# A two-layer graph network on one core: the node work at the end of each layer, cut finer and moved beside the last groups

## The chip, the cores and the metric

The kernel runs on one core of a Trainium2 chip. The metric is the time of one execution on the device in microseconds (us). Three runs of the kernel before took 2262.81, 2264.29 and 2265.05 us; their median is 2264.29 us.

The engines are named as in the profile: PE (TensorE, with PEld for its weight loads), DVE (VectorE), ACT (ScalarE), POOL (GpSimd) and SP (SyncE, which here only issues DMAs).

## The reference

There are 6250 nodes with 128 features and 106250 edges (two directions of 50000 random pairs, and a loop on each node), sorted by destination. Two layers follow one another; cut to what matters:

```
# layer 1: messages weighted by a small network of the edge length
h = silu(silu(emb(edge_weight) @ mlp_w0 + b0) @ mlp_w1 + b1)
w = h @ mlp_w2 + b2                                  # four weights of 32 per edge
ss, vv = (s @ W_up0)[src], (v @ W_up1)[src]          # gathered by source node
mid_s = [w0*ss, w3*dot(vv, Y1)];  mid_v = [w1*ss*Y1, w2*vv]
msg = segment_sum([mid_s, mid_v], dst)
x = layernorm(x + msg @ W_out / 16)
# layer 2: messages from both ends of the edge
m = relu(x[src] @ A + x[dst] @ B + edge_attr_2 @ C + mb1)
agg = segment_sum(m, dst) / max(count, 1)            # then through mW2
upd = relu([x, agg @ mW2 + mb2] @ uW1 + ub1) @ uW2 + ub2 + x
x = layernorm(x + layernorm(upd) * gamma + beta)
```

## The kernel before

**Groups.** The edges are padded to 104 groups (`NG`) of 8 tiles of 128 edges. The last group holds 778 edges: six full tiles, a tile with 10 edges, and a tile that is all padding. In both layers POOL fetches the source rows of a group with 8 indirect DMAs, one per tile (`gather`, L642, from `x_table`; `gather2`, L712, from `src_table`), into one of two buffers `gx`. DVE makes the messages of the group (layer 1: `messages`, lines 1480 to 1507; layer 2: one-hot rows and the sum at L1693), PE multiplies them with one-hot matrices into sums over a window of 128 destination nodes (L1135 and L1263), and DVE adds that window to the accumulator `acc` (`add_window`, L1472), whose address it first loads into a register (L1468). POOL may start group n when DVE is done with group n - 2. Each engine runs its own written-out order, and waits on semaphores; nothing is reordered.

**Steps.** `run_passes` drives PE, DVE and ACT. The first 24 steps of layer 1 (8 in layer 2) are written out one by one, then a loop of eight steps at a time follows, and a few steps that drain the pipeline.

**Node work.** As destinations are sorted, a chunk of 512 nodes is complete some groups after its edges began. The work on it (layer 1: projection `w_out`, addition of x, layer norm, transposition, and the two tables `src_table` and `dst_table` that layer 2 reads; layer 2: mean, two matmuls, two norms, and the output) is cut into eight parts, `side` and `side2`, and one part runs beside each group, 24 groups behind: chunk c beside groups 24 + 8c to 31 + 8c. With `EARLY` = 10 this covers chunks 0 to 9. Chunks 10, 11 and 12 of the 13 are worked on after the last group: by `node_phase(10)` between the layers, and by `last_phase(10)` at the end. The last chunk holds a single tile of nodes, but the phase between the layers treats it like the others.

**The phase between the layers.** SP waits for `acc_all`, loads small weights and the rows of x; ACT copies the sums (L871), PE projects them (L1158), DVE adds and norms (lines 1590 to 1608), PE transposes (L1167) and makes both tables (L1176), ACT copies them (L884), and SP stores them (L497, L499). POOL keeps x (L657, L660) and waits for all stores before the first gather of layer 2. ACT then clears all of `acc` with one copy (L905).

**The phase at the end.** DVE turns the counts into factors (L1727 to L1741), partly by way of a small DMA to DRAM and back (L544 to L565); POOL multiplies the sums by them (L682) and takes part in the norms (L688, L691), and SP stores the rows (L570).

**A second path.** `gen_i` is set to 1 by a test of the data at the start (lines 1342 to 1422). Then all windows are walked for each group, at many times the cost. It isn't taken with these data.

## Time and profile before

| what | value |
|---|---|
| median of three runs | 2264.29 us |
| the profiled execution | 2266.56 us |
| its span | 2264.8 us |
| busy: PE, DVE, ACT, POOL | 1666.9, 1303.5, 539.1, 1627.0 us |
| 1664 indirect DMAs of POOL | 798.9 + 794.0 us busy |
| first and last gather of layer 1 | 47.8 and 1113.4 us |
| first and last gather of layer 2 | 1159.8 and 2218.8 us |
| mean granted clock of PE | 0.852 of 2.4 GHz |

The profiled execution took 1.8 us beyond its span. All spans and starts are of that one execution, counted from its start. Busy time is the time in which an engine works; an engine may be idle and still be the one that everything follows, when it waits for its own issuing.

### The profile page before, as it was taken

The numbers are of one execution on the slowest core, as the hardware profiler recorded it, in microseconds if no ns is written. First come the engines' busy times: TensorE is split into PE (matmuls) and PEld (weight loads), VectorE is DVE, ScalarE is ACT, GpSimd is POOL, SyncE is SP. The second block draws the span as 40 slices with busy tenths as digits, with TensorE's granted clock in tenths as the row PEclk, the third lists the DMA queues.
The fourth block names the chain that finished last, engine by engine and source line by source line (L and its number), as shares of the span: only waits on it lengthen the run. The fifth ranks groups of instructions, "written<-read, shape, count | busy, mean of one in ns | idle before, by whom it ended". The sixth has DMA issues, their size and how long they took to land.

```text
span 2264.8 us, 34085 instructions
## 1 busy us (share of the span) xinstructions
PE 1666.9 (74%) x10691; PEld 1378.0 (61%) x10691; DVE 1303.5 (58%) x2065; ACT 539.1 (24%) x666; POOL 1627.0 (72%) x1706
## 2 busy tenths in 40 slices
PE   4888888888888888888757666666676667676674
PEld 3666666766766666766656555555555555665563
DVE  6776766666666666575534334455455555545544
ACT  3333322221222122222132222222222222222222
POOL 4777777777777777777547777777777777777773
PEclk7999998899899899998967778888887888678776
DMA  7233322222222222222222222222222222222221
GB/s 197 81 93 84 89 75 81 70 73 79 75 67 80 78 67 79 78 71 72 55 74 63 61 60 61 60 65 66 58 66 63 60 66 63 66 58 66 65 60 38
DMA packets 157683, 162.99 MB, mean 72 GB/s; under 512 B 62602, under 2 KB 128068, under 8 KB 157500
## 3 DMA queue, kind: packets, MB, share of 16 engines
q0 software_dynamic: 53632, 109.29, 18.5%
q1 hardware_dynamic: 75303, 38.99, 6.2%
q10 hardware_dynamic: 28693, 14.02, 2.2%
q8 instruction: 30, 0.49, 0.1%
q14 instruction: 25, 0.20, 0.0%
HBM read 143.29 MB, written 18.80 MB: 72 GB/s over the span
## 4 chain that ended last, share of the span: by engine, by line
POOL 58%; issue 28%; DMA 6%; DVE 3%; PE 2%; ACT 1%; DVEq 1%; POOLq 1%; SPq 0%; ACTq 0%
POOL gx L712 32%; POOL gx L642 26%; DMA gx<-x_table,ids 3%; DVE mid L1502 1%; DMA base_i_d<-x1T 1%; ACT acc L905 0%; DVEq L1468 0%; DMA x_table<-mid 0%; POOLq L90 0%; PE ps L1135 0%; DMA ids<-in_ids 0%; DVE mid L1507 0%; DMA gx<-src_table,ids 0%; DVE mid L1504 0%; DVE dot L1499 0%
## 5 line engine op out<-in xcount | busy, mean ns | idle before, releaser
L642 POOL DMA_INDIRECT gx<-x_table,ids x832 | 798.9, 960 | 293.4 <-issue 252.2
L712 POOL DMA_INDIRECT gx<-src_table,ids x832 | 794.0, 954 | 275.4 <-issue 265.3
L1135 PE MATMUL ps<-onehot,mid 128*128 128x128 f32 x3328 | 396.3, 278 | 6.2 <-DVE acc L1472 5.4
L1135 PEld LDWEIGHTS ps<-onehot,mid 128*128 128x128 f32 x3328 | 388.7, 195 | 12.3 <-DVE mid L1507 5.5
L1693 DVE TENSOR_TENSOR mid<-ps,gx 128x1024 f32<-128x1024 f32 x104 | 127.4, 1225 | 385.7 <-DMA gx<-src_table,ids 384.4
L1223 PE MATMUL ps<-rel_in,ones_bf 1*128 1x512 bf16 x208 | 84.1, 494 | 355.3 <-DMA rel_in<-rel_d 289.9
L1236 PEld LDWEIGHTS ps<-bwin,onehot_t 128*128 128x128 f32 x1664 | 299.9, 279 | 64.6 <-issue 64.6
L1236 PE MATMUL ps<-bwin,onehot_t 128*128 128x128 f32 x1664 | 326.1, 375 | 0.0
L1493 DVE TENSOR_TENSOR prod<-gx,ps 128x768 f32<-128x768 f32 x104 | 99.2, 954 | 322.7 <-DMA gx<-x_table,ids 322.7
L1058 PEld LDWEIGHTS ps<-w,hid 128*128 128x128 f32 x1664 | 248.7, 231 | 27.3 <-ACT hid L840 23.4
L1058 PE MATMUL ps<-w,hid 128*128 128x128 f32 x1664 | 253.1, 316 | 10.0 <-ACT hid L840 9.7
L1446 DVE TENSOR_TENSOR onehot<-ps,rel 128x1024 f32<-128x1024 f32 x208 | 252.9, 1216 | 0.2
L1263 PE MATMUL ps<-onehot,hrelu 128*128 128x128 f32 x1664 | 239.8, 306 | 9.0 <-ACT hrelu L943 9.0
L1263 PEld LDWEIGHTS ps<-onehot,hrelu 128*128 128x128 f32 x1664 | 236.6, 226 | 14.1 <-ACT hrelu L943 9.4
L1223 PEld LDWEIGHTS ps<-rel_in,ones_bf 1*128 1x128 bf16 x208 | 12.2, 97 | 373.4 <-issue 311.3
L941 ACT CAST onehot_b<-onehot 128x1024 bf16<-128x1024 f32 x104 | 108.7, 1045 | 422.6 <-DVE onehot L1446 422.6
L943 ACT ACTIVATE hrelu<-mid 128x1024 f32<-128x1024 f32 x104 | 109.9, 1057 | 402.7 <-DVE mid L1693 402.7
L840 ACT ACTIVATE hid<-ps,b 128x512 f32<-128x512 f32 x104 | 71.5, 687 | 519.4 <-PE ps L1050 519.4
L1681 DVE TENSOR_SCALAR onehot_t<-ps,iota_p 125x1024 f32<-125x1024 f32 x104 | 132.2, 1271 | 100.1 <-PE ps L1223 99.7
L1037 PE MATMUL ps<-emb_in,w_all 128*128 128x512 bf16 x104 | 46.4, 446 | 173.6 <-DMA emb_in<-emb_d 155.8
L1037 PEld LDWEIGHTS ps<-emb_in,w_all 128*128 128x128 bf16 x104 | 10.2, 98 | 252.7 <-DMA emb_in<-emb_d 220.0
L1472 DVE TENSOR_TENSOR acc<-acc,ps 128x256 f32 x208 | 86.2, 414 | 60.3 <-PE ps L1135 23.8
(207 smaller groups left out, 1636.8 us busy)
## 6 DMA issues: line engine op xcount, KB each, us to landing
gx<-x_table,ids POOLq DMA_INDIRECT x832
gx<-src_table,ids POOLq DMA_INDIRECT x832
emb_in<-emb_d SPq DMA_DIRECT2D x208, 48.0 KB
bwin<-dst_table SPq DMA_DIRECT2D x104, 62.5 KB
emb_d<-onehot_t SPq DMA_DIRECT2D x39, 128.0 KB, 2.7
mid<-in_x_t SPq DMA_DIRECT2D x13, 256.0 KB, 5.2
x_table<-mid ACTq DMA_DIRECT2D x13, 256.0 KB, 5.0
ids<-in_ids SPq DMA_DIRECT2D x208, 8.0 KB
```

The lines of the kernel that those rows point to most:

```text
L642: pool.indirect_dma_start(out=gx[s][:, t, :], out_offset=None, in_=x_table, in_offset=bass.IndirectOffsetOnAxis(ap=ids[s][:, t:t + 1], axi ...
L712: pool.indirect_dma_start(out=gx[s][:, t, :], out_offset=None, in_=src_table, in_offset=bass.IndirectOffsetOnAxis(ap=ids[s][:, t:t + 1], a ...
L941: act.copy(onehot_b[s][:], onehot[s][:])
L943: act.activation(hrelu[s][:], sums[s], ACT.Relu).then_inc(relu_done, 1)
L1058: mm = pe.matmul(ps[:, 2 + 2 * s + h, t * F:t * F + F], hid[s][:, 1, t * P:t * P + P], w2[:, h, :], start=False, stop=(t == 3))
L1135: mm = pe.matmul(ps[:, 6, c * W:c * W + W], mid[s][:, t, c * F:c * F + F], onehot[s][:, t, :], start=(t == 0), stop=(t == TPG - 1))
L1236: mm = pe.matmul(ps[:, 2 * o + t // 4, col:col + F], onehot_t[o][:, t * P:t * P + P], bwin[o][:], start=True, stop=True)
L1263: mm = pe.matmul(ps[:, 4, c * W:c * W + W], hrelu[s][:, t, :] if c == 0 else ones_bf[:], onehot[s][:, t, :] if c == 0 else onehot_b[s][:, ...
L1446: return dve.tensor_tensor(onehot[s][:], along(ps[:, bank, 0:W], 1, TPG), along(rel[:, bass.ds(n * TPG, TPG)], 2, W), ALU.is_equal)
L1493: dve.tensor_tensor(prod[:], xv, unit, ALU.mult).then_inc(vstep, 1)
L1681: dve.tensor_scalar(onehot_t[s][0:WR, :], ps[0:WR, 6:8, :].rearrange("p b e -> p (b e)"), iota_p[0:WR, 0:1], None, ALU.is_equal).then_inc( ...
L1693: add = dve.tensor_tensor(sums[o], pre, gx[o][:], ALU.add)
```

## The change

The pieces of node work at the end of each layer are arranged anew.

- The loop now covers chunks 0 to 8 (`LOOPED` = 9). Groups 96 to 103 are written out, and two plans say which parts run beside which of them: chunk 9, with some parts up to two steps ahead of their former place, and chunk 10 (`SIDE_PLAN` for layer 1, `SIDE2_PLAN` and `SIDE2_ACT_PLAN` for layer 2). Parts 6 and 7 of chunk 10 in layer 1 come after group 103 on PE and ACT.
- What remains is 5 tiles of nodes (44 to 48) in two pieces, `REST`: two tiles, then three. The new `rest_phase` (layer 1) and `rest_last` (layer 2) on every engine work on these. In layer 1, PE reads `acc` itself. In layer 2, DVE takes the counts straight from `acc`, so the way through DRAM is gone, and POOL has no part in the end.
- The last group is handled as its tiles 0 to 3 and 4 to 6; tile 7 isn't gathered. The second half has its own semaphores (`gathered_h`, `gathered_b`). The window address of that group is loaded ahead of the wait for its sums.
- `acc` is cleared chunk by chunk in part 2 of `side`, and the rest after the tables of layer 1. The source tables are stored by ACT, the destination tables by SP. Small loads (v_rows, bwin) are made earlier.
- At the start DVE sets three spare tiles of `x1n` to zero, SP stores them to both tables beside group 11, and the test of the data has two more terms (`more1`, `more2`).

The diff, cut to its core:

```diff
-EARLY = NG // BODY - SIDE_LAG
+LOOPED = NG // BODY - SIDE_LAG - 1
+EARLY = LOOPED + 2
+TAIL = NG - BODY
+LAST_T = -(-(E - (NG - 1) * GROUP) // P)
+HALF_T = TPG // 2
+REST = ((EARLY * 4, 2), (EARLY * 4 + 2, -(-N // P) - EARLY * 4 - 2))
+REST_TILES = [REST[0][1], REST[0][1] + REST[1][1]]
+SPARE = REST[1][0] + REST[1][1]
+LAST_BANKS = (3, 6)
+OPEN1 = TAIL - 1
+OPEN2 = OPEN1 + 4
+assert HALF_T < LAST_T <= TPG and REST[1][1] == 3
+SIDE_PLAN = {0: [(LOOPED, 0)], 1: [(LOOPED, 1), (LOOPED, 2), (LOOPED + 1, 0)],
+             2: [(LOOPED, 3), (LOOPED + 1, 1), (LOOPED + 1, 2)], 4: [(LOOPED, 5)],
+             5: [(LOOPED, 6), (LOOPED + 1, 3)], 6: [(LOOPED, 7)], 7: [(LOOPED + 1, 5)],
+             8: [(LOOPED + 1, 6), (LOOPED + 1, 7)]}
+SIDE_SLOTS = [cp for k in SIDE_PLAN for cp in SIDE_PLAN[k] if cp[1] in (0, 5, 6, 7)]
+SIDE2_PLAN = {0: [(LOOPED, 0), (LOOPED, 1)], 1: [(LOOPED, 2)],
+              2: [(LOOPED, 3), (LOOPED + 1, 0), (LOOPED + 1, 1)],
+              3: [(LOOPED, 4), (LOOPED + 1, 2)], 4: [(LOOPED, 6), (LOOPED + 1, 3)],
+              5: [(LOOPED, 7), (LOOPED + 1, 4)], 6: [(LOOPED + 1, 6)], 7: [(LOOPED + 1, 7)]}
+SIDE2_ACT_PLAN = {0: [(LOOPED, 1)], 1: [(LOOPED, 2)], 2: [(LOOPED, 4), (LOOPED + 1, 1)],
+                  3: [(LOOPED, 6), (LOOPED + 1, 2)], 4: [(LOOPED, 7), (LOOPED + 1, 4)],
+                  5: [(LOOPED + 1, 6)], 6: [(LOOPED + 1, 7)]}
...
+            def rest_phase():
+                for j, (tile, k) in enumerate(REST):
+                    if j == 0:
+                        sp.wait_ge(tab_ready, 1)
+                    else:
+                        sp.wait_ge(x1t_kept, 1)
+                    sp.dma_start(dst_rows[:, tile:tile + k, :],
+                                 rest_tab[j][:, k:2 * k, :]).then_inc(tab_stored[1], 16)
+                for s in range(2):
+                    sp.wait_ge(tab_stored[s], 32)
...
+            sp.wait_ge(bias_out, 32)
+            sp.dma_start(v_rows[:], v_parts_d.rearrange("o (k f) -> (o k) f", k=3)).then_inc(
+                bias_in, 16)
+            sp.wait_ge(rel_out, 48)
             general = sp.value_load(gen_i[0:1, 0:1], min_val=0, max_val=1)
+            with sp.If(general == 0):
+                sp.wait_ge(side_ready, 4 * (LOOPED + 1))
+                sp.dma_start(rest_x, x_rows[:, REST[0][0]:REST[0][0] + REST_TILES[1], :]).then_inc(
+                    xin_loaded[0], 16)
+            for s in range(2):
...
                     hold(pool)
-                for t in range(TPG):
+                final = isinstance(n, int) and n == NG - 1
+                for t in range(LAST_T if final else TPG):
                     pool.indirect_dma_start(
                         out=gx[s][:, t, :], out_offset=None, in_=x_table,
                         in_offset=bass.IndirectOffsetOnAxis(ap=ids[s][:, t:t + 1], axis=0),
+                    ).then_inc(gathered_h if final and t >= HALF_T else gathered[s], 16)
...
                                  side_copied, 1)
+                if part == 2:
+                    act.copy(acc[:, :, bass.ds(c * CHUNK, CHUNK)],
+                             along(zero[:, 0:1].broadcast_to([P, CHUNK]), 1, 2))
...
+            def rest_phase():
+                for j, (tile, k) in enumerate(REST):
+                    mv = mean_var[j][:, 0:k, 1]
+                    act.wait_ge(mv_ready, REST_TILES[j])
+                    act.activation(std[j][:, 0:k], mv, ACT.Sqrt, bias=eps[:, 0:1]).then_inc(
+                        std_ready, 1)
+                    act.wait_ge(x1t_mm, j + 1)
+                    act.copy(x1T[:, tile * P:(tile + k) * P], ps[:, 1, 0:k * F]).then_inc(
+                        x1t_copied, 1)
+                    act.wait_ge(tab_mm, j + 1)
+                    if j == 0:
+                        act.copy(rest_tab[0][:, 0:2 * k, :], quad(ps[:, 1, :])).then_inc(tab_ready, 1)
+                    else:
+                        act.copy(rest_tab[1][:, 0:k, :], quad(ps[:, 2, 0:k * F])).then_inc(
+                            tab_ready, 1)
+                    act.wait_ge(tab_ready, j + 1)
+                    act.dma_start(src_rows[:, tile:tile + k, :], rest_tab[j][:, 0:k, :]).then_inc(
+                        tab_stored[0], 16)
+                cols = slice(REST[0][0] * P, NP)
+                act.copy(acc[:, :, cols], along(zero[:, 0:1].broadcast_to(
...
+            def rest_out(j):
+                tile, k = REST[j]
+                if j == 0:
+                    pe.wait_ge(h2_act, NG)
+                    pe.wait_ge(acc_add, OPEN2)
+                else:
+                    pe.wait_ge(side_copied, 4 * EARLY)
+                    pe.wait_ge(acc_add, NG)
+                for q in range(k):
...
+            def rest_phase():
+                n, s = NG - 1, (NG - 1) % 2
+                second_layer(n, s)
+                third_layer(n, s)
+                for c, part in SIDE_PLAN[BODY]:
+                    pe.wait_ge(side_copied, side_slot(c, part) - 1)
+                    side(NG, c, part)
+                rest_out(0)
+                pe.wait_ge(mid_ready, n)
+                pe.wait_ge(acc_add, n - 1)
+                segments(1 - s, range(TPG), TPG, seg_outs)
+                pe.wait_ge(acc_add, n)
+                pe.wait_ge(mid_ready, n + 1)
+                segments(s, range(HALF_T), LAST_T, last_outs)
+                rest_turn(0)
+                pe.wait_ge(mid_ready, n + 2)
+                segments(s, range(HALF_T, LAST_T), LAST_T, last_outs)
+                rest_tables(0)
+                rest_out(1)
+                rest_turn(1)
+                rest_tables(1)
...
+                hidden_start(0)
+                hidden(0)
+                pe.wait_ge(relu_done, n)
+                pe.wait_ge(acc2_add, n - 1)
+                segments2(n - 1, 1 - s, range(TPG), TPG)
+                for t in range(TPG):
+                    mm = pe.matmul(ps[:, 4, W:2 * W], ones_bf[:], onehot_b[1 - s][:, t, :],
+                                   start=(t == 0), stop=(t == TPG - 1))
+                mm.then_inc(seg2_done, 1)
+                pe.wait_ge(hu_ready, 1)
+                update_bias(6, slice(2 * F, 4 * F), 2)
+                update(0, 6, 2 * F)
+                pe.wait_ge(onehot_built, n + 1)
+                pe.wait_ge(sums_ready, n)
+                for t in range(LAST_T):
+                    mm = pe.matmul(ps[:, 1, 0:W], ones[:], onehot[s][:, t, :],
+                                   start=(t == 0), stop=(t == LAST_T - 1))
+                mm.then_inc(fold_mm, 1)
+                pe.wait_ge(acc2_add, n)
+                pe.wait_ge(relu_done, n + 1)
+                segments2(n, s, range(HALF_T), LAST_T)
+                update_bias(0, slice(0, REST[1][1] * F), REST[1][1])
+                hidden_start(1)
+                pe.wait_ge(relu_done, n + 2)
+                segments2(n, s, range(HALF_T, LAST_T), LAST_T).then_inc(seg2_done, 1)
+                hidden(1)
+                update(1, 0, 0)
...
+            dve.tensor_scalar(late, due, float(CHUNK * (LOOPED + 1)), base, ALU.min,
                               ALU.subtract).then_inc(range_step, 1)
-            dve.wait_ge(range_step, 3)
+            for more, first, nodes in ((more1, OPEN1, CHUNK), (more2, OPEN2, REST[0][1] * P)):
...
+            def rest_add(j):
+                tile, k = REST[j]
+                done = REST_TILES[j]
+                dve.wait_ge(po_mm, j + 1)
+                dve.wait_ge(xin_loaded[0], 16)
...
+            def rest_phase():
+                n, s, r = NG - 1, (NG - 1) % 2, (NG - 1) // 2
+                k = REST[1][1]
+                prepare(n, s, False)
+                rest_add(0)
+                dve.wait_ge(gathered[s], 128 * r + 16 * HALF_T)
+                messages(n, s, 0, HALF_T, n * VS)
+                dve.wait_ge(seg_done, n)
+                add_window(n - 1, 6, acc_add)
+                rest_norm(0)
+                dve.wait_ge(gathered_h, 16 * (LAST_T - HALF_T))
+                messages(n, s, HALF_T, LAST_T, n * VS + 5)
+                base = dve.value_load(base_sb[0:1, n:n + 1], min_val=0, max_val=NP - W)
+                dve.wait_ge(seg_done, n + 2)
+                dve.wait_ge(acc_add, n)
+                win = acc[:, :, bass.ds(base, W)]
+                first, step = LAST_BANKS[0], LAST_BANKS[1] - LAST_BANKS[0]
+                dve.tensor_tensor(win, win, ps[:, first:first + step + 1:step, 0:W],
+                                  ALU.add).then_inc(acc_add, 1)
+                rest_add(1)
+                rest_norm(1)
+                dve.wait_ge(tab_mm, 2)
+                dve.tensor_copy(rest_tab[1][:, k:2 * k, :], quad(ps[:, 3, 0:k * F])).then_inc(
+                    x1t_kept, 1)
...
+                def means(j):
+                    tile, k = REST[j]
+                    cols = slice(tile * P, (tile + k) * P)
+                    inv_cols = rest_agg[:, tile * P - first:(tile + k) * P - first]
+                    cnt = acc[:, 1, cols]
+                    dve.tensor_scalar(inv_cols, cnt, 1.0, None, ALU.max).then_inc(first_ready, 1)
+                    dve.tensor_scalar(rest_some[j], cnt[0:3, :], 1.0, None, ALU.min).then_inc(
+                        first_ready, 1)
+                    dve.wait_ge(first_ready, 3 * j + 1)
+                    dve.reciprocal(inv_cols, inv_cols).then_inc(first_ready, 1)
...
+                means(0)
+                aggregate(0)
+                step(n, s, n // 2, SIDE2_PLAN[BODY - 1])
+                dve.wait_ge(seg2_done, n - 1)
+                build_onehot(n, s, CONST2).then_inc(onehot_built, 1)
+                dve.wait_ge(gathered2[s], 128 * (n // 2) + 16 * HALF_T)
+                dve.wait_ge(pre_mm, n + 1)
+                dve.wait_ge(relu_done, n - 1)
+                half_sums(0, HALF_T)
+                dve.wait_ge(seg2_done, n)
+                add_window(n - 1, 4, acc2_add)
+                total(0, 6, 2 * F)
+                base = dve.value_load(base_sb[0:1, n:n + 1], min_val=0, max_val=NP - W)
+                dve.wait_ge(fold_mm, 3)
+                dve.wait_ge(acc2_add, n)
+                win = acc[:, 1, bass.ds(base, W)]
+                dve.tensor_tensor(win, win, ps[:, 1, 0:W], ALU.add).then_inc(cnt_ready, 1)
+                dve.wait_ge(cnt_ready, 1)
+                means(1)
+                dve.wait_ge(gathered_b[s], 16 * (LAST_T - HALF_T))
+                half_sums(HALF_T, LAST_T)
+                rescale(0)
+                dve.wait_ge(seg2_done, n + 1)
+                win = acc[:, 0, bass.ds(base, W)]
+                dve.tensor_tensor(win, win, ps[:, 4, 0:W], ALU.add).then_inc(acc2_add, 1)
+                dve.wait_ge(acc2_add, n + 1)
+                aggregate(1)
+                result(0)
+                total(1, 0, 0)
+                rescale(1)
+                result(1)
 
```

## Rows read from the trace of the kernel before

**Rows 1.** The page, part 4: share of the ending chain by line.
```profile
POOL gx L712 32%; POOL gx L642 26%; DMA gx<-x_table,ids 3%; DVE mid L1502 1%; DMA base_i_d<-x1T 1%; ACT acc L905 0%; DVEq L1468 0%; DMA x_table<-mid 0%; POOLq L90 0%; PE ps L1135 0%; DMA ids<-in_ids 0%; DVE mid L1507 0%; DMA gx<-src_table,ids 0%; DVE mid L1504 0%; DVE dot L1499 0%
```

**Rows 2.** The waits of POOL: total us, times, longest us.
```profile
POOL gx L712 <- issue: 265.3, 829, 2.2
POOL gx L642 <- issue: 252.2, 780, 3.2
```

**Rows 3.** The gathers of each layer: ns min/median/max, first and last start.
```profile
L642 POOL DMA_INDIRECT gx<-x_table,ids x832: 946/952/2829, 47.8 to 1113.4; - x167
...
L712 POOL DMA_INDIRECT gx<-src_table,ids x832: 942/945/1412, 1159.8 to 2218.8; - x167
```

**Rows 4.** Timeline, start of the kernel: start us, us, engine, line.
```profile
10.51 0.16 DVE L1361 TENSOR_TENSOR x1T<-x1T 104x1 f32<-104x1 f32 x1
...
15.90 0.74 ACTq L767 DMA_DIRECT2D base_f_d<-x1T  x1
```

**Rows 5.** Timeline, POOL and DVE in groups 101 and 102.
```profile
1100.04 0.41 DVE L1507 TENSOR_TENSOR mid<-ps,dot 128x256 f32<-128x256 f32 x1
...
1104.62 0.95 POOL L642 DMA_INDIRECT gx<-x_table,ids  x1 [0.31 <-issue]
...
1105.91 0.95 DVE L1493 TENSOR_TENSOR prod<-gx,ps 128x768 f32<-128x768 f32 x1 [3.91 <-DMA gx<-x_table,ids]
```

**Rows 6.** Timeline, PE and ACT beside groups 102 and 103.
```profile
1104.21 1.06 PE L1082 MATMUL ps<-m_w,onehot_t 128*128 128x128 f32 x8
...
1105.10 3.74 PE L1135 MATMUL ps<-onehot,mid 128*128 128x128 f32 x32
...
1105.30 0.58 ACT L828 COPY onehot_t<-ps 128x512 f32<-128x512 f32 x1 [1.99 <-PE ps L1082]
...
1109.30 1.12 PE L1050 MATMUL ps<-hid,w 128*128 128x512 f32 x2
...
1111.20 2.05 PE L1058 MATMUL ps<-w,hid 128*128 128x128 f32 x16 [0.78 <-ACT hid L840]
```

**Rows 7.** Timeline, the last group of layer 1.
```profile
1117.15 0.95 DVE L1493 TENSOR_TENSOR prod<-gx,ps 128x768 f32<-128x768 f32 x1 [5.14 <-DMA gx<-x_table,ids]
...
1121.30 0.41 DVE L1507 TENSOR_TENSOR mid<-ps,dot 128x256 f32<-128x256 f32 x1
...
1122.19 5.19 PE L1135 MATMUL ps<-onehot,mid 128*128 128x128 f32 x32 [5.36 <-DVE acc L1472]
```

**Rows 8.** The chain in order of time, after the last segment sums.
```profile
1127.42 0.31 DVEq L1468
```

**Rows 9.** Timeline, node work between the layers.
```profile
1135.06 0.87 DVE L1513 BATCH_NORM_STATS2 stats<-hrelu 128x6 f32<-128x128 f32 x4
...
1138.75 1.11 DVE L1608 TENSOR_SCALAR mid<-hrelu,mean_var,std 128x128 f32<-128x128 f32 x4
...
1144.49 3.62 PE L1176 MATMUL ps<-m_w,mid 128*128 128x128 f32 x16
...
1155.88 0.51 SPq L499 DMA_DIRECT2D dst_table<-mid  x1
...
1159.81 0.98 POOL L712 DMA_INDIRECT gx<-src_table,ids  x1 [9.49 <-DMA dst_table<-mid]
```

**Rows 10.** Windows: length, busy (instructions) of PE, PEld, DVE, ACT, POOL, PEclk.
```profile
147.00:247.00 100.00, 85.51 (x521) 66.74 (x522) 69.13 (x107) 32.25 (x39) 74.35 (x79) 0.91 0.30 85
1013.00:1113.00 100.00, 83.94 (x568) 69.03 (x567) 65.35 (x105) 21.60 (x31) 74.47 (x79) 0.93 0.28 77
```

**Rows 11.** Timeline, the end of layer 2.
```profile
2211.18 1.23 DVE L1693 TENSOR_TENSOR mid<-ps,gx 128x1024 f32<-128x1024 f32 x1 [1.73 <-DMA gx<-src_table,ids]
...
2213.55 3.46 PE L1263 MATMUL ps<-onehot,hrelu 128*128 128x128 f32 x16 [1.84 <-ACT hrelu L943]
...
2231.40 1.73 DVE L1731 RECIPROCAL gx<-gx 128x256 f32<-128x256 f32 x1
...
2262.86 0.34 SPq L570 DMA_DIRECT2D out_rows<-mid  x1
```

## What the change does to the time

> **What bounds the kernel now.** I read the chain of work that ended last first: 58% of it are POOL's indirect DMAs, and its second item is "issue", the pause between two of them [rows 1]. Then POOL's waits: in 1664 gathers nothing but its own issuing held it for more than the odd 0.3 us, 265 + 252 us in all [rows 2]. So inside a layer the time is 832 gathers at the pace that POOL can issue them, (1113.4 - 47.8) / 831 = 1.28 us in layer 1 and 1.27 us in layer 2 [rows 3], and all other engines are cover. Outside of that stand three stretches: 47.8 us before the first gather, 1159.8 - 1113.4 = 46.4 us between the layers, and 2264.8 - 2218.8 = 46.0 us after the last one [rows 3]. The change works on the last two. I keep the clock of the trace of before and follow each engine's new order through them.
>
> **The start: nothing.** One memset and three small DVE operations of about 0.16 us are added ahead of the ranges. These are ready at 10.7 us, and ACT, which stores them, comes to them at 15.9 [rows 4]. The 5 us between hide some 0.9 us of additions; uncovered they would cost that 0.9. The two stores of zeros beside group 11 add two DMA issues to SP and are hidden by the same slack as the side work below. The new terms of the data test keep the fast path: worked out from the inputs, group 95 begins at node 5730 and group 99 at 5965, above the bounds 5632 and 5888, and no group spans more than 65 nodes.
>
> **Inside the layers: 0 to 1.3 us per layer, taken as 0 in layer 1.** The side work of chunk 10 now shares groups 97 to 103 with that of chunk 9. In the fullest step of layer 1 DVE does parts 3 and 1, some 4 us, where it had 2. The trace shows the cover: DVE finished group 101 at 1100.45 and the gather that needs this began at 1104.62, which is 4.2 us of slack, and DVE also stood idle for 3.9 us ahead of the messages of group 102 [rows 5]. So 2 us more move nothing. ACT's chunk-wise clearing (a copy of the size of the 1.0 us ones) goes into similar idle time. Without the cover chunk 10 would cost up to 5 us in each layer. The padding tile gives POOL one gather less, 1.28 us, but that counts only if the chain after it starts at the gather. It doesn't, as the next parts show, so I add nothing for it; the bound is 1.3 us of gain per layer.
>
> **Between the layers.** PE's order beside groups 102 and 103 is at first as before: the sums of group 101 from 1105.1, second layer of 103 at 1109.3, third layer 1111.2 to 1113.25 [rows 6]. New are chunk 10's two table parts: 1.06 us of PE, 0.6 of ACT, 1.06 of PE [rows 6], to 1116.0, as bank 0 must be copied between them. Then `rest_out(0)`, 8 passes of 0.13, to 1117.0; then the sums of group 102, 3.74 us, to 1120.8. DVE has prepared group 103 by 1112.0, but its next item is `rest_add(0)`, which waits for `rest_out(0)`. Queued behind that wait are the messages of the first half, although their tiles have long landed (the fourth was issued at 1108.4). So DVE starts at 1117.05: `rest_add(0)` 1.5 us (two norm rows at 0.22 each [rows 9] and five small pieces), first half of the messages 2.6 us (all eight tiles took 1117.15 to 1121.71, 4.56 us [rows 7]; half of that, and about 0.06 us more for each of the six operations as their fixed part isn't halved), to 1121.1. The window of group 102 is added by 1121.95, as its address costs 0.7 us behind the sums (the two register pieces of the chain [rows 8] and the gap after them). `rest_norm(0)` 0.75, second half (three tiles) 2.2: 1124.9. PE's sums of the first half run from 1122.0 to 1123.9 and are covered; those of the second half take 12 passes, 1.4 us, to 1126.45. The address is already loaded, so the add ends at 1126.9; before, it ended at 1128.55. Up to here all the halving gives only 1.6 us.
>
> The large part comes now: three tiles instead of a pipeline of three chunks. PE makes the first piece's tables (1.0) and `rest_out(1)` (12 passes, 1.5): 1129.0. `rest_add(1)` 1.95: 1131.0. Square root 0.35, reciprocal and three rows at 0.28 [rows 9] 1.1: 1132.45. Transposition 0.6, copy 0.5: 1133.65. Tables, 12 passes: at the lower clock the like took 3.62 / 16 = 0.23 us each [rows 9], at the higher one 0.12 to 0.13 [rows 6]; I take 2.1 us, between the two: 1135.75. Copy 0.5: 1136.3. From the issue of the last table store to POOL's first gather it was 3.93 us [rows 9]; the same now gives 1140.2. Gain: 1159.8 - 1140.2 = 19.6 us. ACT's clearing of `acc` (11.3 us before, 2 now) wasn't on this chain, and SP's store of the other table and the window loads behind it have the 10 us of the first group as cover.
>
> **At the end.** DVE again sets it. `means(0)` and `aggregate(0)`, on two tiles, stand ahead of group 102's step: reciprocal 1.73 us [rows 11], mult 0.4, two small ones 0.45, together 2.55. DVE had 1.73 us of idle there [rows 11], so the sums of group 102 start at 2212.0 in place of 2211.2. Then the window of 101 0.4, part 7 of chunk 10 1.3, one-hot 1.2, first half of the sums 0.7: 2216.9. PE's sums of group 102 start at 2214.7, behind `hidden(0)`, and take 3.4 us (16 of their 24 passes took 3.46 at a mixed clock [rows 11]; all at the higher one would be 2.6, all at the lower 4.3): 2218.1. Address and add 1.1, `total(0)` 1.4: 2220.6; the count window (PE's 14 passes end at 2221.2) 2221.6. `means(1)` has a reciprocal over 384 columns, 1.5 times the 1.73 of 256 [rows 11], 3.35 us in all: 2224.95. Only then come the second half's sums, though the last tile has landed at about 2221: 2225.5. `rescale(0)` 2.65, add and `aggregate(1)` 0.9: 2229.05. PE 1.4, ACT 0.6, PE 1.1: 2232.15. `total(1)` 1.8, root 0.35, `rescale(1)` 3.5 (twelve operations on three tiles), root 0.35, result 1.1: 2239.3. The store: one tile took 2264.8 - 2262.86 = 1.94 us [rows 11], three tiles some 0.6 more: 2241.9. Gain: 22.9 us, for the three-chunk pipeline, the counts' way through DRAM and POOL's part are gone.
>
> **Sum.** 19.6 + 22.9 = 42.5 us off the profiled execution's 2266.56: 2224.1. That execution lies 2.3 us above the median of the three runs (2264.29); against the median it is 2221.8, and I predict 2222 us.
>
> **The clock of PE, by row and by rule.** After 5.4 us without work the sums of the last group took 5.19 us, where the same sums took 3.74 beside groups with more work [rows 6, 7]. The Trainium skill (TensorE: Matmul & The Clock Gate, "HAM oscillation — how this bites in real kernels") says that short bursts with waits between them throw PE back to the low clock again and again, which speaks against fine pieces that hand over between engines. The trace agrees that it can happen between the layers; the time by that rule is that of the second rival.
>
> **Rivals.**
> - *Written-out steps can't be supplied (slower).* Groups 96 to 103 of each layer leave the loop, and each of their instructions is fetched to be used once. If PE, DVE or ACT then needed over 4.2 us more per group than now, POOL would wait; it decides from 42.5 / 16 = 2.7 us beyond the slack, that is 6.9 us per group. At 9 us more per group it would be 16 x 4.8 = 77 us of loss against 42 of gain: 2299. Against it: groups 0 to 23 are written out too, and 147 to 247 us has 79 gathers, as many as the looped 1013 to 1113 [rows 10]. Chance 0.03.
> - *PE at the low clock throughout (less gain).* Some 95 passes on the chain between the layers at 0.23 in place of 0.12 add 9 us beyond what I put in, and some 25 at the end add 2.5: gain 31, time 2233. For it: the low rate in rows 9. Against: PE works nearly without a gap from 1105 to 1127. Chance 0.14.
> - *The shared side steps hold POOL (the change doesn't keep its promise "beside").* If waits between ACT, PE and DVE for chunk 10 use up the 4.2 us, up to 5 us per layer are lost: 2232. The idle times of rows 5 speak against it. Chance 0.10.
> - *The halves do start early.* If `rest_out(0)` comes before 1113, as PE would have to be ahead of where rows 6 show it, the messages of both halves could follow their landing, and each end is some 2 to 3 us earlier, plus the padding tile: 2216. Chance 0.10.
>
> The forecast has the other 0.63. Its own range is 2218 to 2227: plus or minus 2 us for the two clock terms, 2 for the landing of the stores. With the second, third and fourth cases the range goes to 2215 and 2231; beyond lie most of the second case and the first. No case lies near zero: about 0.2% (4.5 us) is what a measurement of this kernel tells from no change. Faster 0.96, within it 0.01, slower 0.03.
>
> **What would show it.** Layer 2's first gather near 1140 and the end 23 to 25 us after the last gather; POOL's waits inside the layers still only "issue"; DVE in the phase between the layers waiting for PE ahead of `rest_add(0)`, not for a gather; the window of group 103 added near 1127; `means(1)` ahead of the last sums. Wrong would be a wait of POOL for DVE in groups 96 to 103, a first gather after 1145, or a DVE that waits for the last gather in either layer.

## The result and the profile after

The changed kernel took 2215.96 us (median of 4 runs, 2211.78 to 2219.89) where the kernel before took 2264.67 in the same session: a ratio of 0.978, 95% interval 0.9767 to 0.9793. That is 48.7 us where 42.5 were forecast. The median lies 6 us under the forecast of 2222 and at the lower edge of the range of 2215 to 2231; the ratio, applied to the forecast's base of 2264.29, gives 2214.5, half a microsecond below it. The profiled execution of the changed kernel is its fastest, 2211.78 us with a span of 2210.0.

The page's chain by line, POOL's waits, and its two groups of gathers (ns min/median/max, first and last start), which answer [rows 1 to 3]:

```profile
POOL gx L806 31%; POOL gx L724 26%; DMA gx<-x_table,ids 3%; DVE mid L1810 1%; DMA ids<-in_ids 1%; DMA base_i_d<-x1T 1%; PE ps L1237 0%; PE ps L1205 0%; POOLq L129 0%; DVE dot L1807 0%; PE ps L1482 0%; DVE mid L1812 0%; PE ps L1454 0%; DVE prod L1801 0%; DMA base_sb<-base_i_d 0%
...
POOL gx L806 <- issue: 264.9, 829, 2.1
POOL gx L724 <- issue: 254.5, 791, 3.1
...
L724 POOL DMA_INDIRECT gx<-x_table,ids x831: 938/944/3367, 44.5 to 1101.1; - x167
L806 POOL DMA_INDIRECT gx<-src_table,ids x831: 938/944/1405, 1127.7 to 2181.9; - x167
```

POOL's issuing is still what bounds both layers: in groups 96 to 103 (layer 1 from about 1020) no wait of POOL for another engine is longer than 0.3 us. The gathers' starts cut the span into five stretches. This table puts them beside the forecast, whose clock is that of the trace before (its last gathers at 1112.1 and 2217.5, one gather of 1.27 us less each). A second profiled execution of the changed kernel (r2_after) shows what varies from one to the next.

| stretch (us) | before | forecast | after | r2_after |
|---|---|---|---|---|
| up to the first gather | 47.8 | 47.8 | 44.5 | 47.7 |
| layer 1, first to last gather | 1065.6 | 1064.3 | 1056.6 | 1055.9 |
| between the layers | 46.4 | 28.1 | 26.6 | 30.5 |
| layer 2, first to last gather | 1059.0 | 1057.7 | 1054.2 | 1054.2 |
| after the last gather | 46.0 | 24.4 | 28.1 | 28.1 |
| span | 2264.8 | 2222.3 | 2210.0 | 2216.4 |

So the forecast of the stretch between the layers holds, that of the end was too good by 3.7 us, and the two layers, which it left as they were, gave 11 to 12 us in these two executions against the first one of before. Over all profiled executions it is less: without the gather less, the ten with both layers as in the changed kernel are shorter than the seven of the kernel before and those made from it by 6.3 us in layer 1 and 2.7 us in layer 2 on average, 9.0 us in all. The 44.5 us at the start aren't a gain: the other seventeen profiled executions of this study begin at 44.5 to 53.7, of both kernels and those made from them.

Timeline between the layers, after (start us, us, engine, line; idle before it):

```profile
1101.39 1.06 PE L1228 MATMUL ps<-m_w,onehot_t 128*128 128x128 f32 x8
...
1104.19 1.00 PE L1315 MATMUL ps<-w_out,acc 128*128 128x64 f32 x8
...
1105.23 0.22 DVE L1907 TENSOR_TENSOR hrelu<-ps,hrelu 128x64 f32<-128x64 f32 x1 [4.31 <-PE ps L1315]
...
1106.62 0.52 DVE L1801 TENSOR_TENSOR prod<-gx,ps 128x384 f32<-128x384 f32 x1
...
1114.44 0.42 DVE L1943 TENSOR_TENSOR acc<-acc,ps 128x256 f32 x1 [1.79 <-PE ps L1237]
...
1121.05 2.81 PE L1336 MATMUL ps<-m_w,x1T 128*128 128x128 f32 x12 [0.57 <-ACT x1T L971]
...
1124.40 0.43 ACTq L980 DMA_DIRECT2D src_table<-hid  x1
...
1127.73 0.96 POOL L806 DMA_INDIRECT gx<-src_table,ids  x1 [6.78 <-DMA src_table<-hid]
```

DVE waits 4.31 us for `rest_out(0)` before it starts on the last group, as forecast. From the last gather (1101.1) on: `rest_add(0)` +4.1 (forecast, from 1112.1: +4.9), window of group 103 added by +13.8 (+14.8), last table store +23.3 (+24.2), POOL's first gather +26.6 (+28.1). These answer [rows 6, 7, 9].

Timeline of the end of layer 2, after:

```profile
2155.20 1.03 PE L1441 MATMUL ps<-rel_in,ones_bf 1*128 1x512 bf16 x2 [6.17 <-ACT mid L1041]
...
2178.16 1.28 DVE L2064 TENSOR_SCALAR onehot_t<-ps,iota_p 125x1024 f32<-125x1024 f32 x1
...
2180.49 1.21 DVE L2076 TENSOR_TENSOR mid<-ps,gx 128x1024 f32<-128x1024 f32 x1
...
2184.32 0.68 DVE L2120 TENSOR_TENSOR mid<-ps,gx 128x512 f32<-128x512 f32 x1
...
2190.28 2.53 DVE L2109 RECIPROCAL hid<-hid 128x384 f32<-128x384 f32 x1
...
2192.74 0.48 DVE L2120 TENSOR_TENSOR mid<-ps,gx 128x384 f32<-128x384 f32 x1
...
2196.61 1.65 PE L1519 MATMUL ps<-hid,mu_w 128*128 128x384 f32 x2 [1.07 <-DVE hid L2115]
...
2206.72 0.86 DVE L2156 TENSOR_SCALAR mid<-mid,mean_var_b,std_b 128x128 f32<-128x128 f32 x3
```

The sums of group 102 (L2076) start 1.4 us before the last gather, where the forecast had 5.5 (2212.0 against 2217.5) and [rows 11] show 7.6. DVE has no idle time ahead of them: it came late, behind a step that had begun late. The first line shows why: two groups earlier PE stood 6.2 us in front of a group's distance rows (L1441), for a copy of ACT.

Windows, which answer [rows 10]: the last 100 us of layer 1, some 80 of them the written-out groups 96 to 103, again hold 79 gathers.

```profile
147.00:247.00 100.00, 83.54 (x531) 65.87 (x540) 69.99 (x108) 32.64 (x40) 74.33 (x79) 0.95 0.31 90
1001.00:1101.00 100.00, 82.61 (x602) 70.03 (x611) 69.02 (x120) 28.43 (x41) 74.20 (x79) 0.97 0.30 84
```

### The profile page after: what moved, and what is told of

It reads as the page before. It is cut to its first block, busy times and chain, and to the rows that moved or that the text cites. A ratio compares the mean times of both kernels' runs of the same rounds, so it can differ in the third digit from the quotient of the medians.

```text
span 2210.0 us, 33671 instructions
## 1 busy us (share of the span) xinstructions
PE 1614.2 (73%) x10554; PEld 1360.6 (62%) x10656; DVE 1309.4 (59%) x2074; ACT 532.1 (24%) x664; POOL 1601.5 (72%) x1691
## 4 chain that ended last, share of the span: by engine, by line
POOL 57%; issue 28%; DVE 5%; DMA 5%; PE 3%; POOLq 1%; DVEq 0%; ACT 0%; SPq 0%; ACTq 0%
POOL gx L806 31%; POOL gx L724 26%; DMA gx<-x_table,ids 3%; DVE mid L1810 1%; DMA ids<-in_ids 1%; DMA base_i_d<-x1T 1%; PE ps L1237 0%; PE ps L1205 0%; POOLq L129 0%; DVE dot L1807 0%; PE ps L1482 0%; DVE mid L1812 0%; PE ps L1454 0%; DVE prod L1801 0%; DMA base_sb<-base_i_d 0%
## 5 line engine op out<-in xcount | busy, mean ns | idle before, releaser
L1205 PE MATMUL ps<-w,hid 128*128 128x128 f32 x1664 | 246.7, 311 | 181.8 <-DMA emb_in<-emb_d 126.4
L2076 DVE TENSOR_TENSOR mid<-ps,gx 128x1024 f32<-128x1024 f32 x103 | 126.1, 1224 | 373.5 <-DMA gx<-src_table,ids 372.1
L1441 PE MATMUL ps<-rel_in,ones_bf 1*128 1x512 bf16 x208 | 79.2, 468 | 344.7 <-DMA rel_in<-rel_d 290.2
L1801 DVE TENSOR_TENSOR prod<-gx,ps 128x768 f32<-128x768 f32 (+1 forms) x105 | 99.2, 945 | 295.3 <-DMA gx<-x_table,ids 295.3
L1205 PEld LDWEIGHTS ps<-w,hid 128*128 128x128 f32 x1664 | 239.2, 224 | 42.0 <-ACT hid L943 38.9
L1441 PEld LDWEIGHTS ps<-rel_in,ones_bf 1*128 1x128 bf16 x208 | 12.0, 96 | 362.9 <-issue 267.6
L1482 PEld LDWEIGHTS ps<-onehot,hrelu 128*128 128x128 f32 x1632 | 228.6, 223 | 7.1 <-issue 6.2
L1482 PE MATMUL ps<-onehot,hrelu 128*128 128x128 f32 x1632 | 231.1, 302 | 0.7 <-ACT hrelu L1063 0.7
L1197 PE MATMUL ps<-hid,w 128*128 128x512 f32 x208 | 118.0, 649 | 0.0
```

Source lines behind the costliest of these rows:

```text
L1197: pe.matmul(ps[:, 1, :], w1[:], hid[s][:, 0, :], start=True, stop=True).then_inc(h2_mm, 1)
L1205: mm = pe.matmul(ps[:, 2 + 2 * s + h, t * F:t * F + F], hid[s][:, 1, t * P:t * P + P], w2[:, h, :], start=False, stop=(t == 3))
L1482: mm = pe.matmul(ps[:, 4, c * W:c * W + W], hrelu[s][:, t, :] if c == 0 else ones_bf[:], onehot[s][:, t, :] if c == 0 else onehot_b[s][:, ...
L2076: add = dve.tensor_tensor(sums[o], pre, gx[o][:], ALU.add)
```

## The experiments

The theory at this point: the change does what the forecast said in both phases; DVE comes late at the end because of the order of ACT's copies; and the pace of layer 1 comes from something not yet found. Ratios are against the kernel before in the same session (its medians there lie between 2265.0 and 2270.4); stretches are of the profiled execution, counted as in the table.

### Both kernels again

> The kernel before, profiled again. In the two profiles at hand the gathers of layer 1 ran at 1.282 us each before and 1.273 after the change, those of layer 2 at 1.274 and 1.270, and the first one began at 47.8 and 44.5 us: together 14.5 us that no step of the forecast has. If the pace and the start vary from one execution to the next, this profile shows another pace than the first (1.27 to 1.28 us in layer 1) and the median stays at 2264. If they belong to the program, it shows 1.282 and 47.8 again.

> The changed kernel, profiled again. Its four runs spread from 2211.8 to 2219.9, the three of before from 2262.8 to 2265.1; the profile at hand is of the fastest. If start and pace vary by execution: median 2216, and this profile, if it is slower, has the stretch between the layers (26.6 us) and the end (28.1 us) unchanged and a slower pace or a later first gather. If the stretches themselves vary, they differ by microseconds here.

Measured: the kernel before 1.0002 (0.9992 to 1.0011), layer 1 1064.9 and layer 2 1057.6 us, medians 952 and 945 ns. The changed kernel 0.9782 (0.9766 to 0.9799), medians 944 and 944, both ends as in the table. The phase between the layers took 30.5 here: DVE got from PE what `rest_add(0)` needs 5.7 us after the last gather, 1.5 later than above; PE made the three-tile tables in 2.93, and the last store needed more time.

```profile
1109.23 0.23 DVE L1907 TENSOR_TENSOR hrelu<-ps,hrelu 128x64 f32<-128x64 f32 x1 [5.69 <-PE ps L1315]
...
1128.76 0.43 ACTq L980 DMA_DIRECT2D src_table<-hid  x1
...
1134.07 0.95 POOL L806 DMA_INDIRECT gx<-src_table,ids  x1 [9.13 <-DMA src_table<-hid]
```

From the issue of that store to the first gather it took 5.3 us, and 3.3 above. So this stretch differs by 3.9 us between two executions of the same kernel: 2.0 in the store, 1.5 in how far PE is when the last gather starts (3.1 to 5.7 us to `rest_add(0)` over the executions with this order), and 0.4 in PE's last pieces.

### r3: the order of ACT's copies at the end of layer 2

```diff
-             2: [(LOOPED, 4), (LOOPED + 1, 1)], 3: [(LOOPED, 6), (LOOPED + 1, 2)],
+             2: [(LOOPED + 1, 1), (LOOPED, 4)], 3: [(LOOPED + 1, 2), (LOOPED, 6)],
```

> Layer 2, groups 98 and 99: ACT copies chunk 10's hidden layer and its update before it takes the roots of chunk 9, not after. Theory: the end lost 4 us to my forecast because these copies queue behind roots that wait for DVE, PE waits for the copies (4.2 us and 6.2 us), and DVE enters group 102 late. Then PE's two waits shrink below 2 us, DVE's sums of group 101 start 3 to 5 us earlier against the last gather, and the end gets 3 to 4 us shorter (25 us), median 3 to 4 us under the changed kernel's. Rival: DVE is late through the amount of its own work in these groups (chunk 9 and 10 together); then the end stays at 28 us within 1 us.

Measured: 0.9768 (0.9749 to 0.9786), end 24.1 us, all else as in the changed kernel. Timeline of r3:

```profile
2152.82 0.60 PE L1441 MATMUL ps<-rel_in,ones_bf 1*128 1x512 bf16 x2 [0.25 <-ACT mid L1041]
...
2180.63 1.22 DVE L2076 TENSOR_TENSOR mid<-ps,gx 128x1024 f32<-128x1024 f32 x1
...
2187.27 0.69 DVE L2120 TENSOR_TENSOR mid<-ps,gx 128x512 f32<-128x512 f32 x1 [2.71 <-DMA gx<-src_table,ids]
```

PE's 6.17 us are 0.25. The sums of group 102 start 6.2 us before the last gather (2186.8), and DVE now waits 2.7 us for a tile. The 4.0 us are those of the profiled stretch; the ratios of r3 and r2_after differ by 0.0014, some 3 us, and their intervals overlap. The theory holds: a root of chunk 9, which waits for DVE, stood on ACT ahead of a copy of chunk 10 that PE needed to go on with the group.

### r4: the padding tile gathered again

In both layers, with the waits to match; one of the places:

```diff
-                for t in range(LAST_T if final else TPG):
+                for t in range(TPG):
```

> The padding tile of the last group is gathered again in both layers, and waited for; nothing is computed from it. By the forecast both ends start from PE and DVE, not from the last gather, so this costs 0 to 0.5 us in all, though the last gather itself is 1.27 us later. Rival: the gather sets the ends; then 1.3 us per layer, 2.5 in all.

Measured: 0.9795 (0.9778 to 0.9811), between the layers 27.3, end 26.4 us, counted from a last gather that is one later. Counted from the seventh tile they are 28.6, between the 26.6 and 30.5 of the changed kernel, and 27.7 beside its 28.1. At the end the added gather doesn't set the path: then the 28.1 us would stand there counted from the eighth tile, and 26.4 do. Between the layers DVE's wait ahead of `rest_add(0)` is again for PE, so nothing there starts at the gather either, as forecast. The times alone can't tell: the ratio is 0.13% above that of r2_after, 2.9 us, with 0.17% either way, which fits 0 as well as the rival's 2.5 us.

### r6: the last group of layer 1 whole

```diff
-                messages(n, s, 0, HALF_T, n * VS)
+                dve.wait_ge(gathered_h, 16 * (LAST_T - HALF_T))
+                messages(n, s, 0, LAST_T, n * VS)
...
-                segments(s, range(HALF_T), LAST_T, last_outs)
+                segments(s, range(LAST_T), LAST_T, last_outs)
...
```

The second pass of messages and of sums is gone, with its waits.

> The changed kernel, with the last group of layer 1 whole again: one pass of messages over its seven tiles, behind rest_add(0) and the wait for the last tile, and one pass of sums. Theory 1 (the forecast's, where the halves bring 1.6 us and DVE's order the rest): from the last gather on, rest_add(0) at +4.1, messages +5.5 to +9.7, the window of group 102 at +10.2, 28 passes of sums to +14.0, the window of group 103 at +14.3 where the changed kernel has +13.3; 1.0 us is lost, the first gather of layer 2 comes 1 us later, time 2216 to 2218. Rival: the halves carry the gain between the layers, as their messages start ahead of the last tile's landing; then 3 us or more are lost. Second rival: nothing is lost, as the longer operations are cheaper by the fixed parts saved (0.3 to 0.5 us).

Measured from `rest_add(0)`, which came at +4.5 here: the window of group 103 9.3 us later (changed kernel 9.2), but `rest_add(1)` 12.4 later (11.3): with one pass of sums PE does the first piece's transposition and tables behind them, on the path. So in this execution the halves bring 1.0 us, near the 1.6 of the forecast, though not at the place it named. The times say more: the ratio, 0.9808 (0.9794 to 0.9823), is 0.0026 above r2_after, some 6 us. The profiled execution, 2218.1 us, was the fastest of four, and the others took 2225.4 to 2225.9; what they spent the rest on is not shown. With intervals that just overlap, the timed runs fit a loss of 1 us as well as one of 6 or more.

### r7: the order between the layers

```diff
+                    if part == 7:
+                        pe.wait_ge(mid_ready, n)
+                        pe.wait_ge(acc_add, n - 1)
+                        segments(1 - s, range(TPG), TPG, seg_outs)
                     side(NG, c, part)
...
-                rest_turn(0)
...
+                rest_turn(0)
+                rest_out(1)
                 rest_tables(0)
-                rest_out(1)
...
-                rest_add(0)
...
                 messages(n, s, 0, HALF_T, n * VS)
+                dve.wait_ge(gathered_h, 16 * (LAST_T - HALF_T))
+                messages(n, s, HALF_T, LAST_T, n * VS + 5)
...
                 add_window(n - 1, 6, acc_add)
+                rest_add(0)
                 rest_norm(0)
...
```

> The changed kernel, with another order between the layers: on DVE both halves of the messages ahead of the window of group 102 and of rest_add(0), on PE the sums of group 102 right behind the first table part of chunk 10, and rest_out(0) behind the second. Theory: DVE's wait of 4.3 us for rest_out(0) stood on the path. Without it, from the last gather on: sums of group 102 +1.4 to +5.1, its window added by +6.3, rest_out(0) to +7.2, sums of group 103 +7.2 to +10.6, its window at +10.8 where it was at +13.3, first gather of layer 2 at about +24.3 where it was +26.6 to +30.5; 2.3 us less in all, time 2213 to 2214. Rival: PE's passes are what bound this stretch and fall to the low clock, or the second half waits for its landing past +5; then the window of group 103 stays within 1 us of +13.3 and the time at 2216.

Measured: 0.9765 (0.9747 to 0.9783), between the layers 23.6 us. Timeline of r7 (last gather at 1108.7):

```profile
1110.29 3.74 PE L1237 MATMUL ps<-onehot,mid 128*128 128x128 f32 x32
...
1119.15 0.42 DVE L1944 TENSOR_TENSOR acc<-acc,ps 128x256 f32 x1 [0.73 <-PE ps L1237]
...
1132.33 0.96 POOL L806 DMA_INDIRECT gx<-src_table,ids  x1 [6.51 <-DMA src_table<-hid]
```

The addition of the window of group 103 begins at +10.5 in place of +13.3, and POOL starts at +23.6 in place of +26.6 with a store that took 3.3 us in both. So the new order, in which DVE's wait of 4.3 us is 0.2, is worth 3.0 beside that execution. PE's order behind the sums changed too, but 2.8 of the 3.0 are there before that part begins. Without the store: the last table store is issued at +20.4 here and at +20.9 in r10, and at +22.7 to +25.3 in the executions with the old order.

### r8: the order at the end

```diff
+                dve.wait_ge(gathered_b[s], 16 * (LAST_T - HALF_T))
+                half_sums(HALF_T, LAST_T)
                 dve.wait_ge(fold_mm, 3)
...
                 means(1)
-                dve.wait_ge(gathered_b[s], 16 * (LAST_T - HALF_T))
-                half_sums(HALF_T, LAST_T)
-                rescale(0)
...
                 aggregate(1)
+                rescale(0)
                 result(0)
```

On ACT, `rest_hidden(1)` goes ahead of the first piece's second root; ACT's copies are as in r3.

> The changed kernel with the order of ACT's copies as in r3_act_order, and another order at the end on DVE: the second half's sums ahead of the count window and means(1), and the last window and aggregate(1) ahead of rescale(0); ACT takes hidden(1) ahead of the second root of the first piece. Theory: the reciprocal of means(1), 2.5 us, and rescale(0), 2.7 us, stood ahead of things that PE waited for. From the last gather on: the second half's sums at +3.7, means(1) done by +7.7, aggregate(1) at +8.3 where r3 had +10.6, and the end at 21.7 us where r3 had 24.1 and the changed kernel 28.1; time 2210 to 2211. Rival: the chain is bound by the tile's landing and by PE at the low clock; then the end stays at 23.5 to 24.1 us and the time at 2212 to 2213.

Measured: 0.9755 (0.9743 to 0.9768), end 21.5 us. Timeline of r8 (last gather at 2190.9):

```profile
2194.33 0.56 DVE L2122 TENSOR_TENSOR mid<-ps,gx 128x384 f32<-128x384 f32 x1 [0.46 <-DMA gx<-src_table,ids]
...
2195.67 2.53 DVE L2111 RECIPROCAL hid<-hid 128x384 f32<-128x384 f32 x1
...
2198.99 1.65 PE L1521 MATMUL ps<-hid,mu_w 128*128 128x384 f32 x2 [2.00 <-DVE hid L2117]
...
2203.00 0.56 DVE L2129 TENSOR_TENSOR mid<-ps,x1n 128x384 f32<-128x384 f32 x1 [0.35 <-PE ps L1533]
```

The second half's sums start at +3.4, right as their tile lands, PE's last hidden pass at +8.1 in place of +10.7 in r3. The reciprocal is as long as before; only what waits behind it is less. The interval of the ratio overlaps a little with that of r2_after (0.9766 to 0.9799); the stretches show the gain.

### r10 and r11: all three orders, and PE kept busy

r10 joins r3, r7 and r8. r11 adds matmuls whose result nobody reads:

```diff
+                for q in range(16):
+                    pe.matmul(ps[:, 4, 0:F], x1T[:, REST[0][0] * P:REST[0][0] * P + P],
+                              m_w1[:, 0, :], start=True, stop=True)
                 rest_turn(1)
...
+                for q in range(12):
+                    pe.matmul(ps[:, 2, 0:F], rest_h[:, 0:P], u_w2[:], start=True, stop=True)
                 hidden(1)
```

> The changed kernel with all three changes of order: ACT's copies beside group 102 of layer 2 (r3), the order between the layers (r7), the order at the end (r8). Theory: the three gains lie in different waits and add up: layer 2's first gather 23.6 us after the last of layer 1, with a landing of the table store like r7's (3.3 us; up to 27 with a slow one), the end 21.5 us after the last gather, 6.6 + 3.0 us less than the changed kernel: 2206 to 2208 us. Rival: they share a bound (PE's clock in both stretches), so that together they give no more than r8 alone, 2212 to 2214.

> r10_all_orders, with 16 matmuls that nobody reads in PE's idle time ahead of the second piece's transposition between the layers, and 12 ahead of hidden(1) at the end. Theory (the clock): PE's last passes in both stretches ran at the low rate, as they came after idle time: 12 table passes 2.54 us (r7), two of hidden(1) 1.65, six of the update 1.65 (r8). Kept busy, they run at the high rate, 0.13 us a pass of 128: table passes 1.6, hidden(1) about 1.0, update 0.8; about 0.9 us less between the layers and 1.5 less at the end, time about 2.4 us under r10. Rival: the rate of these passes isn't set by the idle time just before them, or the filler itself comes late and delays them; then both stretches stay as in r10 or grow by up to 1 us.

Measured: r10 2207.17 us, 0.9749 (0.9736 to 0.9763), between the layers 24.3, end 21.5: the gains add up (7.5 us under r2_after by the ratios, 9.6 expected). r11 2206.41 us, 0.9747 (0.9734 to 0.9761), 23.1 and 21.0. Windows of r10, then of r11 (length, busy of PE, PEld, DVE, ACT, POOL, granted clock; the last two numbers are of the DMA), ahead of and in the three-tile tables:

```profile
1117.00:1119.00 2.00, 0.89 (x3) 0.50 (x3) 1.02 (x4) 0.00 (x0) 0.87 (x1) 0.77 0.43 131
1119.00:1121.00 2.00, 1.43 (x7) 1.42 (x7) 0.00 (x0) 0.48 (x1) 0.13 (x1) 0.50 0.00 0
```

```profile
1117.00:1119.00 2.00, 2.00 (x21) 2.00 (x20) 1.04 (x4) 0.16 (x1) 0.66 (x1) 1.00 0.41 131
1119.00:1121.00 2.00, 1.43 (x13) 1.19 (x12) 0.00 (x0) 0.48 (x1) 0.34 (x1) 1.00 0.00 0
```

And the passes, timeline of r10, then of r11:

```profile
1119.58 2.93 PE L1338 MATMUL ps<-m_w,x1T 128*128 128x128 f32 x12 [0.57 <-ACT x1T L971]
...
2192.69 1.65 PE L1534 MATMUL ps<-u_w,hid 128*128 128x128 f32 x6 [0.67 <-ACT hid L1071]
```

```profile
1120.16 1.61 PE L1338 MATMUL ps<-m_w,x1T 128*128 128x128 f32 x12 [0.57 <-ACT x1T L971]
...
2191.99 0.94 PE L1537 MATMUL ps<-u_w,hid 128*128 128x128 f32 x6 [0.67 <-ACT hid L1071]
...
2193.57 0.55 DVE L2135 TENSOR_TENSOR mid<-ps,x1n 128x384 f32<-128x384 f32 x1
```

In r10 PE had nothing to do for 2.6 us (1115.5 to 1118.1), and the granted clock fell to 0.50 (1.2 GHz) as it took up the transposition, so the tables behind ran at that level; with the filler it stays at 1.00 (2.4 GHz), and twelve passes take 1.61 us in place of 2.93. In kind this agrees with the Trainium skill (TensorE: Matmul & The Clock Gate, "HAM oscillation — how this bites in real kernels"), by which short bursts with waits between them throw PE back to the low clock. At the end both pieces of PE's work became shorter too (1.65 to 0.81 and 1.65 to 0.94), yet the end gains only 0.5 us: the filler held the first back by 0.5, and DVE, which waited for PE there by 0.35 us (last line of r8), is now the later of the two: its line, the last one above, has no wait in r11. The profiled stretches show 1.7 us of gain; the ratios can't tell r11 from r10.

### The pace inside the layers: r5, r9, r12 to r16

In all ten profiled executions of the changed kernel and of kernels made from it with its layer 2 the median gather of layer 1 is 944 ns; in all seven of the kernel before and those made from it, it is 952. Seven kernels ask which part of the change brings that.

r5, POOL's own loop (the kernel before; with `peel=2` it ends two groups earlier and these are written out, in both layers; layer 1's line):

```diff
-            run_steps(pool, NG, 0, 2, gather)
+            run_steps(pool, NG, 0, 2, gather, peel=2)
```

> The kernel before, with one thing of the change: in both layers POOL's loop over groups ends two groups earlier and the last two groups are written out. All other engines are as before. It is to tell where the unforecast 8 us of layer 1 come from: the median gather there was 952 ns before and 944 after, in layer 2 945 and 944. Theory 1: the shape of POOL's own program sets the pace. Then the median of layer 1 is 944 here too, first to last gather about 1057 us in place of 1065, layer 2 1 to 3 us shorter, and the time is about 2255 us. Theory 2: it comes from something else in the changed program (the other engines' code, or where the tables lie). Then the median stays at 952, both layers stay within 1 us of the kernel before, and so does the time (2264 to 2265).

Measured: 0.9993 (0.9985 to 1.0002), medians 952 and 945.

r9, the tables in each other's place (the kernel before):

```diff
-        x_table = dram("x_table", [NP, F])
         src_table = dram("src_table", [NP, F])
+        x_table = dram("x_table", [NP, F])
```

> The kernel before, with the two source tables in each other's place in DRAM (src_table allocated ahead of x_table). After r5 showed that POOL's loop isn't it, this asks whether the 952 ns of layer 1's gathers come from where their table lies. Theory 1 (place of the table): the median of layer 1 falls towards 945 and that of layer 2 rises towards 952; the layers change by some 6 us each in opposite directions, and the time stays at about 2265. Theory 2 (not the place): 952 and 945 as before, both layers within 1 us.

Measured: 1.0001 (0.9992 to 1.0011), medians 952 and 947.

r12, code that is never run, on three engines (the kernel before; on PE, the others alike):

```diff
                 node_phase(0)
+                for q in range(84):
+                    pe.matmul(ps[:, 0, 0:F], m_w2T, u_w1[:, 1, :], start=True, stop=True)
```

> The kernel before, with code added that is never run: in the second path, which these data don't take, 84 matmuls on PE, 226 copies on DVE and 62 on ACT, as many instructions as the changed kernel has more than the kernel before on each. Theory 1 (the 952 or 944 ns of a gather hang on how the program as a whole lies in memory, as the same instructions of POOL have either price in two programs): the median of layer 1's gathers moves from 952, towards 944 or another value, and layer 1 with it by 0.8 us per ns. Theory 2 (neither length nor place of the other engines' code): 952 and 945 as before, time 2265.

Measured: 0.9985 (0.9974 to 0.9996), medians 952 and 945, layer 1 1065.0 us. No shorter gather. The ratio is 3.4 us below one; the only stretch that is short is the phase between the layers, 42.9 us, where other executions of it have 43.7 to 47.3. The profiled execution, 2265.6 us, is 2.1 above the median of r12, so it need not show the gain, and why the ratio is low isn't settled.

r13, groups 96 to 103 written out (the kernel before):

```diff
-    with eng.Fori(0, EARLY) as c:
+    with eng.Fori(0, EARLY - 1) as c:
...
+    for n in range(NG - BODY, NG):
+        step(n, n % 2, n // 2, (EARLY - 1, n - (NG - BODY)))
...
```

> The kernel before, with groups 96 to 103 of both layers taken out of the loop of eight on PE, ACT and DVE and written out, each with the same side work at the same place as before. It is also the first rival of the forecast by itself (written-out steps can't be supplied: slower by 9 us more per group). Theory 1 (writing out costs nothing and isn't where the pace comes from): time 2265, POOL's waits in groups 96 to 103 only its own issuing, medians 952 and 945. Theory 2 (the shape of the other engines' code brings the shorter gathers): the median of layer 1 falls to 944, layer 1 to 1057, time about 2256. Rival (supply): layer 1 or 2 grows by over 5 us.

Measured: 0.9993 (0.9983 to 1.0002), medians 952 and 947. Nothing is lost by writing out, the forecast's first rival by itself, and nothing gained in layer 1.

r14, the change in layer 1 alone:

```diff
-                run_passes(act, BODY, relu, SIDE2_ACT_PLAN, stop=NG - 1)
-                rest_last()
+                run_passes2(act, 0, BODY, relu)
+                last_phase(LOOPED + 1)
```

The other engines' layer 2 is exchanged in the same way, POOL gathers all eight tiles of its last group again, and one copy on ACT behind the tables of layer 1 clears spare columns.

> The changed kernel with layer 2 and the end as they were before: the loop over chunks 0 to 9, eight gathers in the last group, the phase of three chunks with the counts' way through DRAM. The start, layer 1 and the phase between the layers are those of the change; one copy on ACT is added that sets 384 spare columns of x1T to zero. Theory 1 (the shorter gathers come with layer 1's side or the start of the change): median of layer 1 944, layer 1 1056 to 1058 us, between 26.6 to 30.5, layer 2 1055 to 1059, end 46 to 47: time 2235 to 2240. Theory 2 (they hang on layer 2's side or on the program as a whole): median of layer 1 952, layer 1 1065 us, time 2243 to 2248.

Measured: 0.9914 (0.9898 to 0.9931), 2249.02 us; between the layers 27.8, end 46.5. Its gathers:

```profile
L743 POOL DMA_INDIRECT gx<-x_table,ids x831: 949/955/2817, 53.7 to 1119.9; - x167
...
L825 POOL DMA_INDIRECT gx<-src_table,ids x832: 938/944/1412, 1147.7 to 2202.8; - x167
```

Layer 1 of this kernel is that of the changed kernel, its gathers take 955 ns. So their length isn't fixed by what runs in layer 1: exchanging code that runs only later brought 11 ns. This kernel also allocates the same tensors, on the chip and in DRAM, in the same order as the changed kernel, so their places aren't the cause either. The phase between the layers is 18.6 us shorter here than before, where the forecast has 18.3 from last to first gather and 19.6 with the gather less.

r15 and r16, POOL's own program longer (the changed kernel) and shorter (the kernel before), in the path that isn't taken:

```diff
                 gathers2(True)
                 last_phase()
+                last_phase()
```

```diff
-                keep_phase(0)
                 gathers2(True)
-                last_phase(0)
```

> The changed kernel, with POOL's phase at the end written twice in the second path, which these data don't take: 31 more instructions of POOL that are never run. Theory (the length of POOL's program sets the time of a gather): the median of layer 1's gathers rises from 944 to 952 or 955, layer 1 grows by 7 to 9 us, time 2223 to 2225. Rival: 944 in both layers and 2216.

> The kernel before, with POOL's two node phases left out of the second path, which these data don't take: 52 instructions fewer that are never run. Theory (the length of POOL's program sets the time of a gather): the median of layer 1's gathers falls from 952 to 944 or moves otherwise, layer 1 by 0.8 us per ns, time down to about 2257. Rival: 952 and 945, time 2265.

Measured: r15 0.9805 (0.9785 to 0.9825), medians 944 and 944; r16 1.0007 (0.9997 to 1.0016), 952 and 947. Layer 1's median doesn't move in either, so the length of POOL's program alone isn't it. (In layer 2 the kernel before and those made from it have 945 or 947, which no run here explains.) SP's program by itself and several changes at once weren't tried. What sets 944, 952 or 955 stays open.

## Why the prediction was right or wrong

- **What bounds the kernel, and the start.** Right: POOL's waits inside the layers are still its own issuing, and the additions don't show at the start: the first gather begins at 48.0 us on average in the eleven executions with them and at 48.1 in the seven without.
- **"Inside the layers: 0 to 1.3 us per layer, taken as 0 in layer 1."** This is the step that failed. Its reasons held: chunk 10's parts never held POOL for more than 0.3 us in the changed kernel. But it took the pace of [rows 3] as a constant of the operation, and it belongs to the program: the median gather of layer 1 takes 944 ns in place of 952, which over 831 gathers is 6.6 us. Beyond the gather less, layer 1 is 7.7 to 8.4 us shorter and layer 2 3.5 us (there in the mean, 954.3 to 950.5 ns, and hardly in the median): 11 to 12 us in the two pairs above and 9.0 over all executions, at a place where the forecast had nothing and its range 1.3 a layer. Without it the time would have been some 2225 to 2227 (2216.0 and 9.0 to 11.5 more), inside the range and above the 2222. Why the pace differs between programs stays open. [Rows 3] held a warning, 952 beside 945 for the same gather in two places.
- **The padding tile at nothing.** Right by the waits and by the stretch at the end (r4); the times alone don't decide it.
- **Between the layers, 19.6 us.** Right: POOL starts 28.1 us after the last gather by the forecast, 26.6 and 30.5 measured, 27.8 with this part of the change alone (r14). The 2 us that it allowed for the landing of the stores are what two executions differ by (3.3 and 5.3 us, where it put in 3.9). `rest_add(0)` waits for PE as said, but begins at +4.1 and +5.7 in two executions where the forecast has +4.9, a spread that it did not have, and the tables' 12 passes took 2.8 to 2.9 us where 2.1 were put in. The halves, 1.6 us by the forecast, brought 1.0 in the profiled execution (r6).
- **At the end, 22.9 us.** Mis-sized by 3.7 us: 28.1 us after the last gather where 24.4 were forecast. The failed term is its first, "the sums of group 102 start at 2212.0": they began 4.1 us late. I counted DVE's own additions in that stretch and not ACT's order, where roots of chunk 9 that wait for DVE stand ahead of copies of chunk 10 for which PE waits. With that order put right the end is 24.1 (r3), near the forecast's 24.4. Part of that nearness is luck: in r3 DVE ends `aggregate(1)` 10.6 us after the last gather where the forecast has 11.5, and PE's two last pieces with ACT's copy between them then take 4.0 where 3.1 were put in. The waits of the third rival, between ACT, PE and DVE for chunk 10, did arise; they held DVE, which sets the end, and not POOL.
- **The clock.** The forecast took table passes between the two levels; behind PE's pause they ran wholly or mostly at the lower one in every version without filler (2.5 to 2.9 us). The second rival, the low level throughout, didn't come: between the layers sums and the first pieces ran at 0.12 to 0.13 us a pass, and only what followed PE's longer pauses fell, at the end the second half's sums too (six passes in 1.65 us after a pause of 2.9).
- **The other rivals.** Writing out costs nothing (r13). The halves do not start early, as `rest_out(0)` ended at +4.1, not ahead of the last gather; r7 shows what that case was worth with another order, 3.0 us between the layers.

Two slips in its working change nothing: transposition and copy end at 1133.55, not 1133.65, and 2 us for the clock and 2 for the landing give 2218 to 2226, not 2227.

The median came out 6 us under the forecast as the sum of an unforeseen 9 to 12 us and, against it, 3.7 us at the end, with the stretch between the layers from 1.5 better to 2.4 worse.

## What to carry to other kernels

Where an operation stands 1662 times on the path, one nanosecond of it is 1.7 us: give its duration a range of its own, as wide as it differs between places of the same trace, even if the change doesn't touch it. When work is moved beside other work, follow each engine's queue, and not only the engine that bounds: ask what each item waits for and who needs the item behind it. And after a phase is cut finer, look at its waits again, as the order is worth something too: three changes of order gave 7.5 us more (r10, ratio 0.9749 beside 0.9782 of the changed kernel), which makes r10 faster than both kernels.

## What the runs showed of the hardware

- The same gather instruction takes 944 ns at the median in one program and 952 or 955 in another, over a whole layer. The shape of POOL's loop (r5), the places of the two tables (r9), never-run code on PE, DVE and ACT (r12) or POOL (r15, r16), and eight groups written out (r13) didn't move layer 1's median; exchanging the code of layer 2 did (r14), with the same tensors allocated in the same order.
- PE's granted clock fell to 0.50 at or behind pauses of 2.0 and 2.6 us (r10) and of 2.9 and 3.4 us (the changed kernel) between short pieces, and stayed at 1.00 through the same stretches when the pauses were filled with matmuls (r11); 12 passes took 2.93 or 1.61 us.
- A store of 192 KB and the first gather that waits for it are 3.3 us apart in one execution of the changed kernel and 5.3 us in another.
